# A fused two-layer kernel: silu of the first attention on ScalarE, maxima of the second attention over five slots, a query turn in the next step

## The diff under test

First attention: ScalarE takes silu from the bank into silu_g with one instruction per piece, the tile tanh_g and VectorE's instruction go, and the later tanh takes silu_g without the factor of a half. Second attention: the eight rounds of maxima lie in slots 3, 4, 5, 6 and 7 as 1, 2, 1, 2 and 2 (before: 2 in each of slots 3 to 6); the second turn of q and its copy move from slot 7 to slot 1 of the next step, with the waits for banks and for the terms that belong to it; the routing choice moves from slot 2 to slot 1 on VectorE, ahead of the subtraction for the terms. Cut to its core:

```diff
@@ -383,6 +382,7 @@
         token = two("token", [P, 2], U32)
         token_f = sb("token_f", [P, 2])
         no_token = sb("no_token", [P, E1 * TOK // P + 1], U32)
+        MAXIMA_AT = {3: (0,), 4: (1, 2), 5: (3,), 6: (4, 5), 7: (6, 7)}
         for name in ("x3l_landed", "x4_stored", "token_sent"):
             s[name] = sems(name)
         for name in ("kept_made var4 rstd4 xn4_made x4T_ps h4T_made qkv_ps qkv_out high4_made rest4_made mid4_made terms4_made "
@@ -837,7 +837,7 @@
             def gate_tanh(front, j):
                 wait(act, s["o_made"], 2 * (front.n - 2))
                 act.wait_ge(s["silu_made"], 4 * (front.n - 1) + 2 * j + 2)
-                act.activation(gate[front.p][:, j, :], silu_g[j][:], ACT.Tanh, scale=0.5).then_inc(s["gate_made"], 1)
+                act.activation(gate[front.p][:, j, :], silu_g[j][:], ACT.Tanh).then_inc(s["gate_made"], 1)
             def take_aggregate(q, hf):
                 wait(act, s["o_made"], 2 * (q.n - 1) + hf)
@@ -874,9 +874,9 @@
                     if front and g in (3, 4):
                         for h in range(2):
                             m = 4 * (front.n - 1) + 2 * (g - 3) + h + 1
+                            wait(act, s["gate_made"], 2 * (front.n - 2) + g - 2)
                             act.wait_ge(s["g_ps"], m)
-                            wait(act, s["silu_made"], m - 2)
-                            act.activation(tanh_g[h][:], ring[G_BANK[g - 3][h]][:], ACT.Tanh, scale=0.5).then_inc(s["g_tanh"], 1)
+                            act.activation(silu_g[g - 3][:, 512 * h:512 * h + 512], ring[G_BANK[g - 3][h]][:], ACT.Silu).then_inc(s["silu_made"], 1)
                     if tail and g == 1:
                         take_oT(tail, 0)
                     if front and g == 5:
@@ -935,10 +935,13 @@
                     if att and g == 4:
                         take_values(att, 0)
                     if front and g == 1:
-                        wait(act, s["q4_ps"], 2 * (front.n - 1))
+                        wait(act, s["terms4_made"], front.n - 1)
                         act.wait_ge(s["qkv_out"], 2 * front.n)
                         act.activation(high4[:], qk4[:], ACT.Copy).then_inc(s["high4_made"], 1)
+                    if att and g == 1:
+                        take_terms(att, "q4", 1, 0)
                     if front and g == 2:
+                        wait(act, s["q4_ps"], 2 * (front.n - 1))
                         act.wait_ge(s["high4_made"], front.n)
                         act.activation(flat[:, :, 0, :], high4[:].rearrange("q w j (h d) -> q (w j h) d", d=DH), ACT.Copy)
                     if tail and g == 2:
@@ -954,8 +957,6 @@
                     if tail and g == 6:
                         act.wait_ge(s["x5T_ps"], tail.n)
                         act.activation(h5T[:], ring[0][:, 0:SEQ], ACT.Identity, bias=norms[:, 3:4], scale=norms[:, 2:3]).then_inc(s["h5T_made"], 1)
-                    if front and g == 7:
-                        take_terms(front, "q4", 1, 0)
                     if fetch and g == 7:
                         act.wait_ge(s["x4T_ps"], fetch.n)
                         act.activation(h4T[:], ring[1][:, 0:SEQ], ACT.Identity, bias=norms[:, 1:2], scale=norms[:, 0:1]).then_inc(s["h4T_made"], 1)
@@ -1252,9 +1252,11 @@
             def half(fetch, front, att, tail, end):
                 if att:
-                    readers[0] = [(s["q4_out"], 2 * att.n)]
+                    readers[0] = [(s["k4_out"], 2 * att.n - 1)]
                     readers[1] = [(s["q4_out"], 2 * att.n - 1)]
-                elif end:
+                if tail:
+                    readers[0] = [(s["o4_made"], 2 * (tail.n - 1) + 1)]
+                if end:
                     readers[0] = [(s["h5T_made"], end.n)]
                 if front:
                     readers[1] = [(s["h4T_made"], front.n)]
@@ -1262,15 +1264,13 @@
                     if att:
                         scores4(att, g)
                     if front and g in MAXIMA_AT:
-                        maxima(front, 4 * (g - 3))
+                        maxima(front, 2 * MAXIMA_AT[g][0])
                     if front and g == 2:
                         b16 = fill4(0, [(s["high_out"], front.n)], [(s["high4_made"], front.n)]).bitcast(BF16)
                         for w in range(2):
                             for j in range(2):
                                 mm = pe.transpose(b16[:, (2 * w + j) * P:(2 * w + j + 1) * P], high4[:, w, j, :], ident_b[:])
                         mm.then_inc(s["high_ps"], 1)
-                    if front and g == 7:
-                        turn_terms(front, "q4", 1, 0, [(s["max_made"], 16 * front.n)])
                     if front and g == 0:
                         for j in range(2):
                             b = fill4(1 - j, [(s["qkv_out"], 2 * (front.n - 1) + j + 1)], [(s["h4T_made"], front.n)] if j == 0 else [])
@@ -1284,8 +1284,10 @@
                         mm.then_inc(s["logit1_ps"], 1)
                     if att and g >= 1:
                         values4(att, g - 1)
-                    if front and g in MAXIMA_AT:
-                        maxima(front, 4 * (g - 3) + 2)
+                    if front and g in MAXIMA_AT and len(MAXIMA_AT[g]) > 1:
+                        maxima(front, 2 * MAXIMA_AT[g][1])
+                    if att and g == 1:
+                        turn_terms(att, "q4", 1, 0, [(s["max_made"], 16 * att.n)])
                     if tail and g == 1:
                         turn_values(tail, 1, 1)
                     if tail and g == 2:
@@ -1656,13 +1658,6 @@
                         v_sum(front, 3)
                     if tail and g == 4:
                         gated_output(tail, 1)
-                    if front and g in (3, 4):
-                        for h in range(2):
-                            m = 4 * (front.n - 1) + 2 * (g - 3) + h + 1
-                            wait(dve, s["gate_made"], 2 * (front.n - 2) + g - 2)
-                            dve.wait_ge(s["g_tanh"], m)
-
-                            dve.scalar_tensor_tensor(silu_g[g - 3][:, 512 * h:512 * h + 512], tanh_g[h][:], 1.0, ring[G_BANK[g - 3][h]][:], ALU.add, ALU.mult).then_inc(s["silu_made"], 1)
                     if front and g == 3:
                         dve.wait_ge(s["sq_reduced"], 6 * front.n)
                         inverse_root(inv3[:], norm3[:], 6 * HEADS, s["inv_made"])
@@ -1750,19 +1745,6 @@
                     if end and g == 1:
                         dve.wait_ge(s["logit1_ps"], end.n)
...
-                    if front and g == 1:
-                        dve.wait_ge(s["high4_made"], front.n)
-                        dve.tensor_tensor(qk4[:], qk4[:], high4[:], ALU.subtract).then_inc(s["rest4_made"], 1)
...
-                    if end and g == 2:
                         for j in range(2):
                             n = chain.step(dve.max(top_b[:, j, :], logit[:, j, :]))
...
                         dve.tensor_tensor(prior_b[:, 2, :], prior_b[:, 1, :], onehot_b[:, 1, :], ALU.add).then_inc(s["prior1_made"], 1)
+                    if front and g == 1:
+                        dve.wait_ge(s["high4_made"], front.n)
+                        dve.tensor_tensor(qk4[:], qk4[:], high4[:], ALU.subtract).then_inc(s["rest4_made"], 1)
...
@@ -1791,9 +1785,10 @@
                         n = chain.step(dve.tensor_tensor(tk[:, :, 3, :], qk_flat[:, half_n:, :], tk[:, :, 4, :], ALU.subtract))
                         chain.need(n)
                         dve.sem_inc(s["terms4_made"], 1)
-                    if front and g in (3, 4, 5, 6):
-                        for r in range(4):
-                            take_maxima(front, 4 * (g - 3) + r)
+                    if front and g in MAXIMA_AT:
+                        for i in MAXIMA_AT[g]:
+                            take_maxima(front, 2 * i)
+                            take_maxima(front, 2 * i + 1)
                     if tail and g == 3:
                         wait(dve, s["sum_made"], tail.n - 2)
                         dve.wait_ge(s["y4_ps"], tail.n)
```

More of the change, by code:

```diff
@@ L312, in build_program @@
         v = two("v", [P, 2, HEADS * DV])
-        tanh_g = two("tanh_g", [P, 512])
         silu_g = two("silu_g", [P, HEADS * DV])
@@ L330, in build_program @@
         for name in ("x2_made qk_squared qk_copied v_squared v_copied "
-                     "sq_reduced g_tanh silu_made gate_made qk_scaled high_made terms_made terms_ps qkT_act qkT_dve inv_made v_made "
+                     "sq_reduced silu_made gate_made qk_scaled high_made terms_made terms_ps qkT_act qkT_dve inv_made v_made "
                      "score_ps relu_made attn_made attn_made_pool attn_read aggr_out aggr_sq_made o_norm_made o_len_made o_tanh_made "
@@ L1184, in _ @@
             readers = [[], []]
-            MAXIMA_AT = (3, 4, 5, 6)
             LAST_USER = (15, 13, 14)
@@ L1778, in half @@
                         dve.tensor_tensor(prior_b[:, 2, :], prior_b[:, 1, :], onehot_b[:, 1, :], ALU.add).then_inc(s["prior1_made"], 1)
```

(12 more changed lines are left out.)

## The program it belongs to

```python
# first attention, 16 heads, keys of 16, values of 64
queries, keys, values = (l2norm(queries), l2norm(keys), l2norm(values))
sim = jnp.einsum('bhid,bhjd->bhij', queries, keys)
attn = jnp.square(jax.nn.relu(sim))
aggr = jnp.einsum('bhij,bhjd->bhid', attn, values)
out = tanh_norm(aggr) * jnp.tanh(jax.nn.silu(gates))
...
return out @ Wout

# second attention, 16 heads of 8
scores = jnp.einsum('bhqd,bhkd->bhqk', q, k) / jnp.sqrt(jnp.float32(D))
attn = jax.nn.softmax(scores, axis=-1)
o = jnp.einsum('bhqk,bhkd->bhqd', attn, v)
x = x + (o @ wo + bo)
hn2 = _layernorm(x, ln2_g, ln2_b).reshape(-1, h)
logits = hn2 @ gate_w + gate_b
idx = jnp.argmax(logits, axis=-1)
```

## Baseline

| what | value |
|---|---|
| median of 3 runs | 1919.56 us (1918.91 to 1931.79) |
| the profiled execution, its own time | 1941.67 us |
| its span on the core | 1939.6 us |
| mean granted clock of TensorE, share of full speed | 0.769 |
| busy: TensorE matmuls | 1308.6 us (67%) |
| busy: TensorE weight loads | 869.2 us (45%) |
| busy: VectorE | 1239.9 us (64%) |
| busy: ScalarE | 739.9 us (38%) |
| busy: GpSimd | 919.2 us (47%) |

### One profiled run, no edit

The page is one execution under the profiler, slowest core; times in us unless marked ns, Lnnn a source line. Parts: engine busy times, 40 slices in busy tenths (PEclk is TensorE's granted clock), DMA queues, the critical chain, the costliest instruction groups (busy, mean ns, idle before and its releaser), DMA issues.

```text
span 1939.6 us, 27744 instructions
## 1 busy us (share of the span) xinstructions
PE 1308.6 (67%) x8554; PEld 869.2 (45%) x8555; DVE 1239.9 (64%) x2884; ACT 739.9 (38%) x1205; POOL 919.2 (47%) x996
## 2 busy tenths in 40 slices
PE   3434223478887878888887778377777777774775
PEld 1223112335665656666665667233333333332664
DVE  6868761178786777777776873356757666753443
ACT  1101101245453444554554443155554545442332
POOL 2346566457666556666665643213222223222663
PEclk7555555588886887888887887679888878877898
DMA  4000003400000000000000000300000000000210
GB/s 128 22 15 24 13 2 77 101 10 1 8 8 7 7 6 6 6 6 6 6 6 6 4 3 4 109 7 17 9 17 8 17 8 16 8 11 13 63 57 12
DMA packets 73493, 41.41 MB, mean 21 GB/s; under 512 B 23825, under 2 KB 68729, under 8 KB 73424
## 3 DMA queue, kind: packets, MB, share of 16 engines
q1 hardware_dynamic: 53040, 28.88, 5.4%
q0 software_dynamic: 20384, 11.67, 3.0%
HBM read 31.63 MB, written 23.87 MB: 29 GB/s over the span
## 4 chain that ended last, share of the span: by engine, by line
PE 43%; DVE 28%; issue 11%; POOL 6%; ACT 6%; another core or an unknown queue 2%; DMA 2%; POOLq 1%; DVEq 0%; SPq 0%; ACTq 0%
PE psum L1110 10%; PE psum L1216 4%; PE psum L1161 4%; DVE terms L1736 3%; DVE o L1571 3%; POOL xe_dram L573 2%; PE psum L1147 2%; PE psum L1239 2%; PE psum L1343 2%; PE psum L1356 2%; PE psum L1249 2%; PE psum L1119 2%; PE psum L1138 2%; PE psum L1277 1%
## 5 line engine op out<-in xcount | busy, mean ns | idle before, releaser
L1110 PE MATMUL psum<-v,attn 128*128 128x64 f32 x2048 | 293.9, 304 | 30.4 <-ACT aggr L845 17.3
L1110 PEld LDWEIGHTS psum<-v,attn 128*128 128x128 f32 x2048 | 278.0, 217 | 66.3 <-issue 45.7
L1736 DVE TENSOR_REDUCE terms<-psum 128x2 bf16<-128x512 f32 x256 | 165.5, 691 | 56.1 <-PE psum L1239 47.0
L695 POOL TENSOR_SCALAR veps<-meanvar 128x2 f32<-128x2 f32 x32 | 6.1, 191 | 378.9 <-DVE meanvar L1714 377.7
L914 ACT ACTIVATE prob<-psum 128x512 f32<-128x512 f32 x256 | 138.5, 596 | 88.9 <-PE psum L1204 88.9
L609 POOL DMA_INDIRECT yg<-ye_dram,routel x128 | 139.5, 1090 | 65.9 <-issue 35.9
L1216 PE MATMUL psum<-prob,v 128*32 128x256 f32 x1024 | 164.1, 450 | 1.1 <-ACT pvT L919 0.8
L573 POOL DMA_INDIRECT xe_dram<-rows_out,route x128 | 129.8, 1014 | 39.6 <-issue 39.6
L830 ACT ACTIVATE attn<-psum 128x1024 f32<-128x1024 f32 x128 | 129.8, 1015 | 9.7 <-PE psum L1093 8.6
L1119 PE MATMUL psum<-ident,o 128*128 128x128 f32 x256 | 52.2, 371 | 117.4 <-DVE silu_g L1665 79.8
L1239 PE MATMUL psum<-k_highT,q_highT 32*128 32x256 bf16 x512 | 63.2, 335 | 76.5 <-DVE terms L1736 70.8
(11 more groups left out here) (296 smaller groups left out, 2996.4 us busy)
## 6 DMA issues: line engine op xcount, KB each, us to landing
x4n_dram<-x4n SPq DMA_DIRECT2D x16, 256.0 KB, 4.6
w<-in_w POOLq DMA_DIRECT2D x48, 64.0 KB, 2.8
x_in<-in_x SPq DMA_DIRECT2D x8, 256.0 KB, 2.8
xe_dram<-zero_rows SPq DMA_DIRECT2D x8, 256.0 KB, 3.3
x_dram<-x1s SPq DMA_DIRECT2D x8, 256.0 KB
xe_dram<-rows_out,route POOLq DMA_INDIRECT x128
xe<-xe_dram SPq DMA_DIRECT2D x16, 128.0 KB
x1l<-x_dram SPq DMA_DIRECT2D x16, 128.0 KB, 2.2
```

Of the source, the lines that this page charges most:

```text
L1110: mm = pe.matmul(psum[:, 4 + j, (head % HALF) * DV:(head % HALF + 1) * DV], attn[g % RING][:, h, c * SEQ + j * P:c * SEQ + (j + 1) * P], v ...
L1736: dve.tensor_reduce(terms4[:, 0, j, head:head + 2, 6, 0], bank[4 + a2].rearrange("q (b k) -> q b k", b=2), AX, ALU.max, negate=True).then_ ...
```

## Timing with the edit

The edit saved 3.3% of the run time.

The changed kernel takes 1863.77 us (median of 10 runs, 1852.14 to 1880.26), the kernel before on the same chips 1925.46 us (10 runs, 1916.94 to 1944.6): ratio 0.9668, 95% interval 0.9628 to 0.9709, or 62 us. The two profiled executions lie further apart (spans 1939.6 and 1863.6 us), since that of before was one of its longer ones.

A forecast was written before the change was run, and what follows sets the result against it. The prediction held that no engine is full and a chain passed between TensorE and VectorE sets the pace. It summed 1919.6 - 40 (first attention) - 24 (second attention) = 1856 us, range 1820 to 1900.

The forecast's parts named there:

- Of 2.7 us per step I count 2.5 as saved: First attention: removing 64 VectorE silu instructions from the chain of waits saves 16 x 2.5 = 40 us.
- the first pair: First attention: two VectorE silu instructions per step, 1.46 us, said to stand ahead of the norm's root and scaling.
- The second pair: First attention: two VectorE silu instructions per step, 1.27 us, behind the product for o, where the transposes of o wait.
- I count 1.5 us a step: Second attention: saving from spreading the maxima and moving the turn of q, 24 us in all.
- The rival: Table reloads 42 us, first attention's saving refilled, 1 us lost per step: about 1970 us; slower by over 1%: 0.06.

## Looking back

### Why the total was right and both of its terms were off

The prediction was 1856 us (1820 to 1900), the kernel took 1863.8. Its sum was 40 us from the first attention and 24 us from the second. With each part put in alone the first brought 26.5 us (16 to 37 by its interval) and the second 42.6 us (35 to 50). Two errors of opposite sign nearly cancelled; that the total came out so close is luck.

**The main cause of the gain is the second attention's part: alone it made the kernel 42.6 us faster, of 62 us for the whole change.** It has two pieces. One is that the eight rounds of row maxima lie in five slots instead of four. With only the maxima put back into four slots, the rest of the change left in, the ratio to the kernel before went from 0.9668 to 0.9813, so some 28 of the 62 us hang on the spreading (23.5 us by the stage's length in the profiles). The other is the turn of q moved to the next step, which makes the room in slot 7, with the routing choice: some 10 us by the ratios, whose intervals overlap. By the median step the shares are the other way round, 1.1 us of 2.7 for the spreading and 1.6 for the turn with the routing choice, so which piece is the larger stays open.

The spreading works in two ways. VectorE's reductions fill its gap at the step's end: its idle time there, summed over all steps, was 99.9 us before, 85.6 us with the maxima put back into four slots and 47.0 us with five. And the long wait of TensorE in slot 3 is broken up (2.75 us before, two waits of 1.33 and 1.64 us after), so that TensorE spends 6.3 us of a step at 1.2 GHz instead of 13.2 us; over the stage it is 116 us instead of 191. How much is the clock's: with eight needless matmuls put into that wait of the kernel before, the kernel got faster by 13 us and its median step went from 31.8 to 30.5 us. The same addition to the change with four slots raised the mean clock from 0.83 to 0.89, but the step went only from 30.2 to 30.0 us, against 29.1 us with five slots. So the clock carries some 0.2 to 1.3 us of the step's 2.7 us; that the rest is overlap follows by subtraction alone. An exact split stays open, since each of the two lengthens the other's waits.

**"Of 2.7 us per step I count 2.5 as saved" is the step that failed in the first attention.** It took nearly all of silu's time on VectorE, two pairs of instructions a step, as time on the chain. Behind the first pair came the inverse root of the norm, and GpSimd was at its gate products and its square. Silu, which reads PSUM, ran at its usual 0.68 us beside them; the root's short instructions do not. They now begin with these products, in one step that can be set beside one of before some 3 us earlier against them, and last until GpSimd's product ends. Summed over all steps, the four kinds of root instruction that were held took 33.6 us before (11.2 + 6.6 + 3.4 + 12.4) and 62.3 us after (5.0 + 12.2 + 21.5 + 23.6): 28.7 of silu's 42.0 us came back. When GpSimd's products were made to wait for the root, three of the four kinds fell back to their short times in every step and the fourth in all but one. The ratio did not follow, 0.9706 against 0.9668 with overlapping intervals: the hold then fell on VectorE's own squares, 148.3 us instead of 100.4.

The Trainium skill, "SBUF — State Buffer", section "SBUF: two separate sides", says that VectorE and GpSimd share a pair of ports as a lock: a VectorE instruction in a mode that uses two ports, or with two inputs in SBUF while GpSimd's reads SBUF, and a GpSimd instruction exclude each other, and the first to start holds the pair for its whole instruction. The trace agrees: in the step read, instructions of 0.93, 0.97 and 1.87 us end within 0.12 us of the end of GpSimd's instruction.

The part still saved more than the 13.3 us that are left of silu's 42.0, because 19.2 us of idle time in which VectorE had stood before silu, nearly all for ScalarE's tanh, went too. The second pair, behind the product for o, shows on TensorE: the transposes of o wait 17.2 us less.

**"I count 1.5 us a step" in the second attention was too small**; the step fell by 2.7 us. The direction was read rightly: a round fewer in slots 3 and 5, two in slot 7 in place of the turn. Mis-sized was what the gap of 5.36 us at the step's end can take, and left out was the granted clock, although the page before shows it. The 70.8 us in which TensorE waited for the maxima were the wrong pool to draw from: that wait grew to 82.1 us while the kernel got faster.

**Right were:** silu on ScalarE costs what tanh did (597 and 596 ns); tables are loaded only a few times (two more loads of 1.28 us each, not two a step); the turn of q and its copy in front of the transposes of the highs (the rounded q and k for the rough scores) are roughly hidden by the earlier routing choice. In most steps these transposes wait 0.35 us for ScalarE's copy, and VectorE's product behind them starts after 0.15 to 0.18 us of idle time.

**The rival** of 1970 us, tables reloaded twice a step, the first attention's saving refilled by waits for GpSimd and 1 us a step lost before the maxima, had one part that came true: the first attention's saving was refilled in part by waits for GpSimd. Its own terms add up to 1978 us (1919.6 + 42 + 16).

### What to carry to other kernels

When work leaves an engine, ask what will run in its place and beside whom: an instruction that went undisturbed beside another engine may have covered time in which its successor cannot run. Before counting a wait as a saving, look for the idle gap that the moved work can fill; here the gap of VectorE at the step's end told more than TensorE's wait. And look at the granted clock stretch by stretch: here 13.2 us at half the clock stood behind a wait of 2.75 us, and with two shorter waits it was 6.3 us, so breaking a wait up is worth trying even where the sum of the waits does not fall.

### What was not expected of the hardware

Eight needless matmuls in each step of the second attention made the kernel before faster, by 0.68% (0.25 to 1.12%), while TensorE's mean clock in that stage went from 0.82 to 0.87. And single steps in all traces but one, of the kernel before too, are 3 to 9 us longer for reasons the profile does not name; with the maxima in four slots, one such stretch in the chain of waits reads:

```profile
1587.10 8.00 another core or an unknown queue
```

Their number differs from trace to trace, from none to three; that they make a good part of the spread of the times is likely, but not shown.
